# Triangular Newton iteration on P'P in place of a column-by-column orthogonal factor

## What was changed

The `gb` chain goes. A triangular matrix M (64 x 64) is formed eleven times from the Gram matrix, which is brought towards the identity each time: stage `na` (product, copy), stage `nb` (product, then a masked copy that is the next M and a plain copy that is the next Gram matrix), and beside them stage `ny`, which applies M to the transposed P (12 times). Stages `ng` and `n0` make the first Gram matrix and the first scale. Then come a transposition (`pt`), the correcting product (`pq`) and the operands (`pu`). The 64-step sign chain `lu` starts only after `pu`, on 128 partitions instead of 64 or 72, without `lx`; its signs are no longer multiplied into U but into the scales of the rotation's copies `rz` and `rw` (stage `sg`), so that `ru` does not wait for them. Steps at `LATE` are now held back while `lu` steps are left.

```diff
+S_NT, S_FAST = 11, 5
-CHAIN = "gb", "g1", "g2", "lu", "l1", "l2", "l3"
+CHAIN = "na", "nb", "lu", "l1", "l2", "l3"
-        late = LATE if heads["pe"]["gb"] else float("inf")
+        late = LATE if heads["pe"]["lu"] else float("inf")
...
+    put(-60.0, "ng")
+    put(-59.9, "n0")
+    for k in range(S_NT + 1):
+        for j, stage in enumerate(("na", "nb", "ny") if k < S_NT else ("na", "ny")):
+            if (stage, k) != ("na", S_NT):
+                put(-59.0 + 0.1 * k + 0.01 * j, stage, k)
+    for k, stage in enumerate(("pt", "pq", "pu")):
+        put(-53.0 + 0.1 * k, stage)
     for k in range(D):
         s = -50.0 + 0.01 * k
-        for stage in ("gb", "g1", "g2") if k < D - 1 else ("gb",):
-            put(s, stage, k)
-        for stage in ("lx", "lu", "l1", "l2", "l3") if k < D - 1 else ("lx", "lu"):
+        for stage in ("lu", "l1", "l2", "l3") if k < D - 1 else ("lu",):
             put(s + LU, stage, k)
...
 # ScalarE
                 elif stage == "rz":
...
+                    w.wait_ge(*at("sg"))
-                    e.copy(ZT, bank["ru", i][:, 0:128 * G]).then_inc(SEM["rz"], 1)
+                    e.activation(ZT, bank["ru", i][:, 0:128 * G], ACT.Identity, scale=SGN[:, 1:2]).then_inc(SEM["rz"], 1)
+                elif stage == "ny":
+                    k = i[0]
+                    w.wait_ge(*at("ny", k))
+                    e.copy(QOT[:, :], bank["ny", i][0:64, 0:C]).then_inc(SEM["nyc"], 1)
...
 # VectorE
+                elif stage == "na":
+                    k = i[0]
+                    w.wait_ge(*at("na", k))
+                    e.tensor_copy(TN[:, :], bank["na", i][0:64, 0:D]).then_inc(SEM["nat"], 1)
+                elif stage == "nb":
+                    k = i[0]
+                    w.wait_ge(*at("nb", k))
+                    w.wait_ge("d_lf", 16)
+                    if k:
+                        w.wait_ge(*at("ny", k - 1))
+                    e.tensor_tensor(MN[(k + 1) % 2][:, :], bank["nb", i][0:64, 0:D], NW[:, 3 if k < S_FAST else 0, :], ALU.mult).then_inc(SEM["nbm"], 1)
+                    e.tensor_copy(GN[:, :], bank["nb", i][0:64, 0:D]).then_inc(SEM["nbc"], 1)
...
+                elif stage == "pu":
+                    w.wait_ge(*at("pu"))
+                    w.wait_ge("d_late", 48)
+                    e.scalar_tensor_tensor(LF[:, :], bank["pu", i][:, 0:D], -0.5, EH[:, :], ALU.mult, ALU.add).then_inc(SEM["puf"], 1)
...
 # TensorE
+                elif stage == "na":
+                    k = i[0]
+                    bk = take(stage, i)
+                    w.wait_ge("d_lf", 16)
+                    m = MN[k % 2][:, :]
+                    w.wait_ge(*at("nbm", k))
+                    if k:
+                        e.matmul(bk[0:64, 0:D], NW[:, 1, :], m, start=True, stop=False)
+                    w.wait_ge(*at("nbc", k))
+                    e.matmul(bk[0:64, 0:D], GN[:, :], m, start=(k == 0), stop=True).then_inc(SEM["na"], 1)
+                elif stage == "nb":
+                    k = i[0]
+                    bk = take(stage, i)
+                    e.matmul(bk[0:64, 0:D], eye[0:64, 0:D], NW[:, 2, :], start=True, stop=False)
+                    w.wait_ge(*at("nat", k))
+                    e.matmul(bk[0:64, 0:D], MN[k % 2][:, :], TN[:, :], start=False, stop=True).then_inc(SEM["nb"], 1)
...
+                elif stage == "lu":
+                    k = i[0]
+                    bk = take(stage, i)
+                    w.wait_ge(*(at("lf", k - 1) if k else at("puf")))
+                    c = first_col(k)
+                    e.matmul(bk[:, 0:D - c], eye[0:64, k:k + 1].to_broadcast([64, 128]), LF[0:64, c:D], start=True, stop=True).then_inc(
+                        SEM["lp"], 1)
```

More of the change, by code:

```diff
@@ L26 @@
 S_SQ = 12
+S_NT, S_FAST = 11, 5
+TRACE, GROW = 32.0, 1.3
 SCALE = HD ** -0.5
@@ L614, in order @@
                     put(s + 0.74 + 0.02 * t, "re", r, t)
+    put(-60.0, "ng")
[6 more added lines that the diff above has]
+        put(-53.0 + 0.1 * k, stage)
     for k in range(D):
         s = -50.0 + 0.01 * k
-        for stage in ("gb", "g1", "g2") if k < D - 1 else ("gb",):
-            put(s, stage, k)
-        for stage in ("lx", "lu", "l1", "l2", "l3") if k < D - 1 else ("lx", "lu"):
+        for stage in ("lu", "l1", "l2", "l3") if k < D - 1 else ("lu",):
             put(s + LU, stage, k)
[L622 to L625, removed]
+    put(-45.0, "sg")
     s = SQ - 3
@@ L706, in program @@
         JW = sb("JW", [128, 16])
[L707 to L711, removed]
+        AQ, LF = sb("AQ", [72, 2, D]), sb("LF", [128, D])
+        LC, PH, EH = sb("LC", [128, 2, 2]), sb("PH", [128, D]), sb("EH", [128, D])
+        NQ, GN, TN = sb("NQ", [64, 4 * D + C]), sb("GN", [64, D]), sb("TN", [64, D])
+        NW, QOT = NQ[:, 0:4 * D].rearrange("p (k j) -> p k j", k=4), NQ[:, 4 * D:]
+        QO, PW = sb("QO", [72, 2, D]), sb("PW", [64, 2, D])
+        MN = [sb(f"MN{i}", [64, D]) for i in range(2)]
+        RN, SGN = sb("RN", [64, 2]), sb("SGN", [128, 2])
         WE = packC[3][:, 2048:2912], sb("WM2", [17, 864])
@@ L806, in over @@
                 return [at("re", i[0], i[1])]
-            if stage == "gb":
-                return [at("gu", i[0]) if i[0] < D - 1 else at("gr", D - 1)]
+            if stage == "ng":
+                return [at("nbc"), at("ngd")]
+            if stage == "na":
+                return [at("nat", i[0])]
+            if stage == "nb":
+                return [at("nbm", i[0] + 1), at("nbc", i[0] + 1)]
+            if stage == "ny":
+                return [at("nyc", i[0])]
+            if stage == "pt":
+                return [at("pte")]
+            if stage == "pq":
+                return [at("pqw")]
             if stage == "lu":
                 return [at("lf", i[0])]
-            if stage == "pq":
-                return [("pqw", 1), ("pqt", 1)]
             if stage == "pu":
-                return [("pua", 2)]
+                return [("pua", 2), ("puf", 1)]
             if stage == "e1":
@@ L875, in sync_program @@
             e.dma_start(AQ[:], a["qr"].rearrange("(h p) j -> p h j", h=2)).then_inc(SEM["d_qr"], 16)
-            e.dma_start(LF[:], a["signs"][0:64, 0:D]).then_inc(SEM["d_lf"], 16)
-            e.dma_start(ONE[:], a["signs"][:, D:2 * D]).then_inc(SEM["d_lf"], 16)
-            e.dma_start(ALT[:], a["signs"][:, 2 * D:3 * D]).then_inc(SEM["d_lf"], 16)
+            e.dma_start(NQ[:], a["newton"]).then_inc(SEM["d_lf"], 16)
             e.dma_start(condT1[:], a["condT"][0:128]).then_inc(SEM["d_first"], 16)
@@ L943, in gpsimd_program @@
             w = Waits(e)
-            e.memset(halfp[:], 0.5).then_inc(SEM["z_pool"], 1)
+            e.memset(halfp[:], -0.5).then_inc(SEM["z_pool"], 1)
             for k in range(NVA):
@@ L968, in gpsimd_program @@
                     u = i[0]
+                    w.wait_ge("d_small", 32)
                     w.wait_ge(*at("ln_v", u))
@@ L1002, in gpsimd_program @@
                         e.tensor_tensor(X[:, b:b + 2, :], X[:, b:b + 2, :], GM[m % 2][:], ALU.add).then_inc(SEM["madd"], 1)
-                elif stage == "gp":
-                    u = i[0]
+                elif stage == "ng":
                     w.wait_ge("z_pool", 1)
-                    w.wait_ge(*at("gr", 2 * u + 1))
-                    e.tensor_tensor(IS[:, 2 * u:2 * u + 2], RC[:, 2 * u:2 * u + 2], halfp[0:72, :].to_broadcast([72, 2]), ALU.pow).then_inc(
-                        SEM["gp"], 1)
+                    w.wait_ge(*at("ngd"))
+                    e.tensor_tensor(RN[:, 1:2], RN[:, 0:1], halfp[0:64, :], ALU.pow).then_inc(SEM["ngp"], 1)
         def scalar_program(e):
@@ L1194, in scalar_program @@
                     for t in range(2):
-                        ins = e.copy(WZ[64 * t:64 * t + 64, 128 * t:128 * t + 128], bank["rr", i][64 * t:64 * t + 64, 128 * t:128 * t + 128])
+                        ins = e.activation(WZ[64 * t:64 * t + 64, 128 * t:128 * t + 128], bank["rr", i][64 * t:64 * t + 64, 128 * t:128 * t + 128],
+                                           ACT.Identity, scale=SGN[64 * t:64 * t + 64, 1:2])
                     ins.then_inc(SEM["rw"], 1)
-                elif stage == "lx":
+                elif stage == "ng":
+                    w.wait_ge(*at("ngd"))
+                    e.copy(GN[:, :], bank["ng", i][0:64, 0:D]).then_inc(SEM["nbc"], 1)
+                elif stage == "ny":
                     k = i[0]
[L1199 to L1207, removed]
+                    w.wait_ge(*at("ny", k))
+                    e.copy(QOT[:, :], bank["ny", i][0:64, 0:C]).then_inc(SEM["nyc"], 1)
                 elif stage == "pu":
+                    w.wait_ge("puf", 1)
                     w.wait_ge(*at("pu"))
@@ L1583, in vector_program @@
                     e.tensor_tensor(xv, xv, yv, ALU.add).then_inc(SEM["re"], 1)
-                elif stage == "g1":
+                elif stage == "ng":
+                    w.wait_ge(*at("ng"))
+                    w.wait_ge("d_first", 48)
```

(103 more changed lines are left out.)

12 lines of the change are left out of this document (5 added, 7 removed), and 4 rows, old and new, of the table gsc.

## The computation

```python
def _L1_cond_ref(x, cond, P, W, b):
    U, _ = jnp.linalg.qr(P)
    R = _rotation(cond, W, b)          # expm of a skew matrix made from cond
    z = jnp.einsum('btn,nd->btd', x, U)
    z_rot = jnp.einsum('btd,bde->bte', z, R)
    x_rot = x + jnp.einsum('btd,nd->btn', z_rot - z, U)
    return x_rot
...
x = _L0_cond_ref(x, ...); x = _L1_cond_ref(x, ...); x = _L2_cond_ref(x, ...); x = _L3_cond_ref(x, ...)
```

## Baseline

| | |
|---|---|
| median of 3 runs | 378.74 us (373.16 to 379.55) |
| span of the profiled execution | 370.3 us (cores 366.5 to 370.3) |
| TensorE busy, with the `hum` products | 353.8 us (96%) |
| `hum` products on their main buffer (page, line L1722) | 97.6 us, x1354 |
| VectorE busy | 219.6 us (59%) |
| ScalarE busy | 170.0 us (46%) |
| GpSimd busy | 79.4 us (21%) |

### Its profile

How to read it: one execution, slowest core, us unless ns; L and a number is a source line. 1 busy time by engine, 2 the same in 40 slices (tenths; PEclk the granted TensorE clock), 3 DMA queues, 4 the chain that set the end, 5 groups by cost and what they waited for, 6 DMA issues and landing times.

```text
span 370.3 us, 9554 instructions; the slowest of 8 cores (366.5 to 370.3 us)
## 1 busy us (share of the span) xinstructions
PE 353.8 (96%) x3795; PEld 307.2 (83%) x3795; DVE 219.6 (59%) x958; ACT 170.0 (46%) x392; POOL 79.4 (21%) x103
## 2 busy tenths in 40 slices
PE   3999999999999999999999998999999999899995
PEld 3696969997788787888899787787998888799994
DVE  2686884556766786888876158374447357523711
ACT  5143646036324526645441225757262654764631
POOL 2312187401116131242200040012221002012000
PEclk9989995556556888999999999899999698999999
DMA  5856326000000000001131050000000000000000
GB/s 110 187 173 172 123 67 184 5 0 8 0 3 2 3 0 3 2 3 38 57 106 55 2 194 3 0 3 4 0 2 2 2 2 1 2 3 2 16 2 16
DMA packets 10048, 14.35 MB, mean 39 GB/s; under 512 B 2598, under 2 KB 6401, under 8 KB 9876
## 3 DMA queue, kind: packets, MB, share of 16 engines
q1 hardware_dynamic: 10004, 13.74, 13.2%
HBM read 13.43 MB, written 0.31 MB: 37 GB/s over the span
## 4 chain that ended last, share of the span: by engine, by line
PE 70%; issue 16%; DVE 8%; ACT 2%; POOL 1%; SPq 1%; DMA 1%; POOLq 0%; ACTq 0%; DVEq 0%
PE p_S L1722 14%; PE p_B L1708 7%; PE p_B L1901 5%; PE p_B L1858 5%; PE p_B L1714 4%; PE p_B L1911 4%; PE p_B L1722 3%; PE p_S L1804 3%; DVE s_MX L1421 3%; PE p_B L1813 3%; PE p_B L1936 3%; PE p_S L1776 2%; PE p_B L1975 2%; PE p_B L1788 1%; PE p_B L1823 1%
## 5 line engine op out<-in xcount | busy, mean ns | idle before, releaser
L1722 PE MATMUL p_S<-s_eye 128*128 128x128 bf16 x1354 | 97.6, 232 | 6.2 <-DMA s_eye<-in_eye 5.8
L1722 PEld LDWEIGHTS p_S<-s_eye 128*128 128x128 bf16 x1354 | 86.9, 105 | 10.6 <-DMA s_eye<-in_eye 5.8
L1007 POOL TENSOR_TENSOR s_IS<-s_RC,s_halfp 72x2 f32<-72x2 f32 x32 | 22.4, 699 | 106.8 <-DVE s_RC L1588 95.0
L1203 ACT ACTIVATE s_XN<-s_AQ,s_ONE,s_IS 64x1 f32<-64x1 f32 x64 | 23.7, 383 | 40.1 <-PE p_B L1911 38.2
L1421 DVE TENSOR_REDUCE s_MX<-p_S 128x4 f32<-128x512 f32 x48 | 31.0, 680 | 1.8 <-PE p_S L1776 1.6
L1901 PE MATMUL p_B<-s_AQ 72*72 72x17 f32 (+42 forms) x236 | 29.2, 250 | 0.1
L1858 PE MATMUL p_B<-s_pC,s_H 128*128 128x144 f32 (+1 forms) x220 | 29.1, 288 | 0.0
L1175 ACT ACTIVATE s_H<-p_B,s_pC 128x256 f32<-128x256 f32 (+1 forms) x46 | 21.0, 477 | 17.6 <-PE p_B L1708 17.3
L1611 DVE TENSOR_SCALAR s_PH<-p_B 72x1 f32<-72x1 f32 x62 | 13.4, 217 | 24.6 <-PE p_B L1911 24.1
L1858 PEld LDWEIGHTS p_B<-s_pC,s_H 128*128 128x128 f32 (+1 forms) x220 | 27.6, 190 | 0.3 <-issue 0.2
L1125 ACT ACTIVATE s_Pm<-p_S 128x1024 f32<-128x1024 f32 x24 | 24.5, 1025 | 6.5 <-PE p_S L1804 6.3
(11 more groups left out here) (285 smaller groups left out, 701.0 us busy)
## 6 DMA issues: line engine op xcount, KB each, us to landing
s_pC<-in_rotw SPq DMA_DIRECT2D x8, 256.0 KB, 3.6
s_SG<-in_main SPq DMA_DIRECT2D x6, 288.5 KB, 3.1
s_GATE<-gates SPq DMA_DIRECT2D x3, 576.0 KB, 4.0
s_pC<-in_pack SPq DMA_DIRECT2D x1, 1450.0 KB, 6.6
s_SGS<-in_mains SPq DMA_DIRECT2D x6, 180.3 KB, 3.2
s_pC<-in_mod SPq DMA_DIRECT2D x2, 432.0 KB
s_pC<-in_pack SPq DMA_DIRECT2D x2, 362.5 KB, 6.4
s_pC<-in_rott SPq DMA_DIRECT2D x8, 64.0 KB, 4.2
```

The lines of the kernel that those rows point to most:

```text
L1203: e.activation(XN[:, k % NXN, :], AQ[0:64, 0, k:k + 1], ACT.Identity, bias=ONE[0:64, k:k + 1], scale=IS[0:64, k:k + 1]).then_inc(SEM["lx"], 1)
L1722: e.matmul(bk[:, 0:128], warm, warm, start=True, stop=True)
```

## Timing with the edit

Run time went up by 4.3%.

The changed kernel takes 396.27 us (median of 4 runs, 390.57 to 400.56) against 377.22 us (4 runs, 373.16 to 379.55): slower by a ratio of 1.0431, 95% interval 1.0261 to 1.0601.

A forecast was written before the change was run, and what follows sets the result against it. Latency of chains was taken to bound the kernel up to the rotation. Signs from 55 us plus 141 us end at 196 us; the rotation copy near 198 instead of 209.52 us gives 378.74 - 12 = 367 us, range 350 to 388 us.

The forecast's parts named there:

- Newton and signs add up: Before the rotation: eleven Newton iterations come first and only then 64 sign steps, signs starting at 55 us, ending at 196 us.
- the stretch up to the rotation is bound by chains: Up to the rotation: latency bounds the kernel, not throughput; column chain from 8.4 to 183.9 us, sign chain until 201.40 us.
- The third block's weight work: Held until the signs are through, it moves into the second block and may take back a microsecond or two.
- the term for all that stands before the signs: From 8.4 us: 39 us for eleven iterations at 3.5 us, 8 us for scale, transposition, correction and operands; 47 us.
- with one chain less to queue behind, I take 2.2 us a sign step: Sign chain after the Newton part: 2.2 us a step, between the alone and the contended pace, 141 us in all.
- The tail between the last sign product and the rotation copy: After the sign chain: about 1.5 us forms the signs; 8 us of the 12 us gain is tail no longer following them.
- The way to the other side: Early steps stay contended: iterations 4.5 us, sign steps 2.5 us, signs end at 226 us, about 397 us; slower had chance 0.14.

## Looking back

### Why the prediction was wrong

The change was forecast to bring 12 us, to 367 us; it cost 19 us by the medians (396.27 us) and 16 us by the ratio, and the range of 350 to 388 us did not hold it. The main cause of the outcome is that the 64 sign steps, a chain that used to run beside the column chain from 18.4 us on, start only when the Newton part is through, at 79.5 us on the slowest core. The first block hides only 33 of them; the last 30 run with nothing else on TensorE but products nobody reads, for 56 us. With the last 32 sign steps left out and all else kept, the kernel took 344.38 us; with six of the eleven iterations left out, it was level with the kernel before (ratio 0.994).

That Newton and signs add up was in the forecast's own sum. What failed is the price that it put on work beside the first block, in two terms. Point by point:

- That the stretch up to the rotation is bound by chains and that the rest follows unchanged was right: the rotation copy is 23.7 us later, and from there to the end it is 159.5 us against 160.8 us. The third block's weight work, feared for a microsecond or two, took nothing back.
- The larger failed step is the term for all that stands before the signs: 47 us were put down, 71 came, so the signs were to start at 55 us and started at 79.5 us. That is 24 of the 35 us by which the rotation copy at 198 us was missed. An iteration was put at 3.5 us, "some queueing" included, and took 5.0 us; with TensorE for itself, and at a higher clock, it takes 2.54 us. The scale, transposition and operands were put at 8 us and took 17 us (6 before the first iteration, 10 after the last).
- The other failed step is "with one chain less to queue behind, I take 2.2 us a sign step". A step took 2.38 us on average, 2.86 us beside the first block and 1.86 us alone. Removing the column chain did not free the contended pace: beside the first block the sign chain makes 6 steps in 20 us at the half clock and 8 at the full one, and it made 6 and 8 in the kernel before (at 0.56 and 0.91 of full speed). What stands between its steps now is the first block, in the orders of TensorE and VectorE, with the lower clock there. This term missed by 9 us.
- The tail between the last sign product and the rotation copy was to shrink from 8.1 to 1.5 us and shrank to 3.5 us, because the rotation's first product, which no longer needs the signs, still stood behind them in the order. This missed by 2 us. By its own figures the forecast gave the tail 6.6 of the 12 us, and not the 8 that it names.
- The way to the other side was named with 4.5 us an iteration, 2.5 us a step, signs until 226 us and 397 us, and was given too small a chance. That its time is so close is in part luck: it has the signs start some 13 us too early and take some 10 us too long.

The clock was tried as the other explanation. The cores of the changed kernel lie between 375.7 us (clock 0.934) and 392.8 us (0.885), so it has a share in which core is slowest. It explains only a small part of the loss: in one execution of each kernel, over 20 to 120 us, where the clock is low in both kernels, a core of the changed kernel with the same clock as the slowest core before (0.69) takes 388.8 us against 370.3 us. Letting the signs start beside the Newton part, with all the work kept, gave 378.5 us on a core with 0.60 in that stretch, where the changed kernel has 392.8 us with 0.60. With the signs so placed the whole took 380.25 us in that execution, still more than the kernel before.

With the products that nobody reads, which fill TensorE's gaps, taken out of both kernels up to the last sign step, the changed one is still 10 us slower (394.61 against 384.46 us). The rest of the 16 to 19 us goes with what filling brings the kernel before (8 us) and not the changed one, whose 30 lone steps it makes about 0.2 us longer each, an estimated 6 us. The Trainium skill, page "TensorE: Matmul & The Clock Gate", section "What's actually happening", says that the gated clock is the default and that activity releases it. The traces agree in part: with TensorE running only the Newton part and filling products between, the 64 x 64 product of an iteration took 0.28 us near 33 us, and without the filling products, beside the first block, it took 0.42 us near 37 us. But there the profile lists TensorE as busy for all of 20 to 40 us, so its busy share does not tell which clock it got.

Giving the Newton part TensorE for itself brought its end forward by 25 us and the time not at all (ratio 1.0539): the first block then stood beside 46 sign steps instead of 33. How much of a step's wait beside the first block is the lower clock and how much the other work in the orders was not separated.

### What to carry to other kernels

Two chains that overlap cost the longer one; a shorter replacement for the first helps only if the second can still start early. So work out when the last chain starts and how many of its steps the neighbouring work can hide, and price the others at their lone pace. Take the contended pace of a step from the trace beside the work that stays, not from the thought that the removed chain was what it waited for. And hurrying a chain in an engine's fixed order is paid for by the work it overtakes, if that work hides the next chain.

### What the runs showed of the hardware

- Products put in to keep TensorE's clock up made a lone latency chain slower: 1.88 us a step at the full clock with them, 1.64 us at the half clock without (11 steps in 20 us against 12). They gained 8 us in the kernel before, where the chains ran beside other work.
- The listed clock can be wrong up to its first change. In the changed kernel without filling products, the window view lists 1.00 for 20 to 40 us, while the second product of an iteration is as long there as at the half clock; columns are window, length, busy of PE, PEld, DVE, ACT and POOL (each with its count), clock, DMA share, GB/s.

```profile
20.00:40.00 20.00, 20.00 (x80) 10.99 (x79) 7.24 (x38) 7.06 (x26) 1.81 (x3) 1.00 0.52 147
```

```profile
36.74 0.42 PE L1932 MATMUL p_B<-s_TN,s_MN 64*64 64x64 f32 x2
```

The same product took 0.28 us at 33.11 us in the kernel that gave TensorE to the Newton part. The mean clocks of the pair without filling products are therefore not used above. In the kernel before it is the same for the first microseconds: the view lists 1.00 throughout, and 25 filling products took 2.85 us and then 1.56 us.

```profile
5.79 2.85 PE L1722 MATMUL p_S<-s_eye 128*128 128x128 bf16 x25 [5.79 <-DMA s_eye<-in_eye]
...
11.77 1.56 PE L1722 MATMUL p_S<-s_eye 128*128 128x128 bf16 x25
```

The Trainium skill, page "TensorE: Matmul & The Clock Gate", section "Seeing it yourself", warns that the recorded clock events are unreliable and should be cross-checked; these rows agree.
